# Half of the transposes around layer one taken from TensorE and given to VectorE, GpSimd and DMA

## What was changed

Behind the second batch norm, batches 0 to 7 go as before. Batches 8 to 15 are normed by GpSimd, turned in 32x32 blocks by VectorE, and moved to their places by DMA through DRAM; GpSimd adds them to X during the first pairs of L1. For the LSTM's result, batches 8 to 15 are turned by PE; batches 0 to 7 are finished in the first round of p = 4 and are turned in blocks by VectorE during the second, moved by DMA, and added to X by GpSimd. The parts of bias_w, before done by ScalarE, GpSimd and VectorE at the start of L2, are computed by GpSimd during the rounds of p = 4. At the start of L2 some operations change their order.

```diff
+            TURNED = 8
+            s_bt = sem(c, "bn2_blocks_turned")
+            s_bl = sem(c, "bn2_blocks_in_dram")
+            s_bm = sem(c, "bn2_blocks_moved")
+            s_bx = sem(c, "bn2_moved_rows_added")
+            n_turned = [nc.alloc_sbuf_tensor_at(f"bn2_turned_{k}", [P, BLOCKS, 2, P], f32, offset=at)
+                        for k, at in enumerate((G1_first_at, H_rows_at, H_rows_at + 8 * N, H_rows_at + 16 * N))]
+            n_raw = [nc.alloc_sbuf_tensor_at(f"bn2_moved_{k}", [P, BLOCKS, 2, P], f32, offset=PT_rows_at + 8 * N * k) for k in range(4)]
+            n_rows = [nc.dram_tensor(f"bn2_rows_{k}", (P, BLOCKS, 2 * P), f32, kind="Internal").ap() for k in range(4)]
+
+            def late_row(b):
+                return n_raw[(b - TURNED) // 2][:].rearrange("p a s x -> p (a s x)")[:, (b % 2) * N:(b % 2 + 1) * N]
+
+            def normed_late(b):
+                nc.gpsimd.tensor_scalar(late_row(b), H1[:, 0, b], bn_scale[:, C1:C1 + 1], bn_shift[:, C1:C1 + 1],
+                                        ALU.mult, ALU.add).then_inc(s_late, 1)
+
+            def blocks_turned(dve, b):
+                dve.wait_ge(s_late, b - TURNED + 1)
+                nc.vector.transpose(n_turned[(b - TURNED) // 2][:, :, b % 2].rearrange("p a (t i) -> p a t i", t=NT),
+                                    late_row(b).rearrange("p (t a j) -> p a t j", t=NT, a=BLOCKS)).then_inc(s_bt, 1)
+
+            @block.sync
+            def _(sp):
+                for k in range((B - TURNED) // 2):
+                    sp.wait_ge(s_bt, 2 * k + 2)
+                    sp.dma_start(n_rows[k], n_turned[k][:].rearrange("p b s x -> p b (s x)")).then_inc(s_bl, 16)
+                    sp.wait_ge(s_bl, 16 * (k + 1))
+                    for b in range(BLOCKS):
+                        sp.dma_start(n_raw[k][b * STREAM:(b + 1) * STREAM].rearrange("p a s x -> p a (s x)"),
+                                     n_rows[k][:, b].rearrange("(a p) x -> p a x", a=BLOCKS)).then_inc(s_bm, 16)
+                sp.wait_ge(s_bm, 16 * (B - TURNED) // 2 * BLOCKS)
...
                 normed(0)
                 normed(1)
                 power_out(1)
                 ln_std(act, ln, 0)
                 ln_apply(act, ln, 0, 0)
                 power_out(2)
-                normed(2)
                 ln_apply(act, ln, 1, 0)
                 ln_std(act, ln, 1)
                 power_out(3)
-                normed(3)
                 ln_apply(act, ln, 0, 1)
...
+                pool.wait_ge(s_sc, 8)
+                pool.wait_ge(s_y2, LATE)
+                for b in range(TURNED, B - 2):
+                    normed_late(b)
                 ln_split(pool, ln, 0, 0)
                 ln_split(pool, ln, 1, 0)
+                normed_late(B - 2)
+                normed_late(B - 1)
...
                 power_tile(3)
-                turned(2)
                 pe.wait_ge(s_jlo, NT)
                 pe.wait_ge(ln.ready[0], 2)
                 aggregate(bank[4][:], HN[0], AT).then_inc(s_a1, 1)
-                turned(3)
...
                 ln_rstd(dve, ln, 0)
                 add(1)
                 ln_stats(dve, ln, 1)
-                add(2)
+                blocks_turned(dve, 8)
                 ln_rstd(dve, ln, 1)
-                add(3)
+                blocks_turned(dve, 9)
+                blocks_turned(dve, 10)
...
-                all_pairs(act, pair)
+                act.wait_ge(s_bl, 16)
+                pair(0, True, 3)
+                act.wait_ge(s_bl, 16 * 2)
+                pair(1, False, 3)
+                act.wait_ge(s_bl, 16 * 4)
+                with act.Fori(0, PAIRS - 5) as j:
+                    pair(j + 2, False, 3)
+                for left in (2, 1, 0):
+                    pair(PAIRS - 1 - left, False, left)
...
-                ln_split_all(pool, ln, s_a1)
+                def moved_add(b):
+                    pool.wait_ge(s_bm, 16 * BLOCKS * ((b - TURNED) // 2 + 1))
+                    xb = X[:, b].rearrange("p t (a j) -> p t a j", a=BLOCKS)
+                    rows_b = n_raw[(b - TURNED) // 2][:, :, b % 2].rearrange("p a (t j) -> p t a j", t=NT)
+                    nc.gpsimd.tensor_tensor(xb, rows_b, xb, ALU.add).then_inc(s_bx, 1)
+
+                ln_split(pool, ln, 0, 1, s_a1, 1)
+                ln_split(pool, ln, 1, 1, s_a1, 2)
+                for b in range(8, 12):
+                    moved_add(b)
+                ln_split(pool, ln, 0, 2, s_a1, 3)
+                ln_split(pool, ln, 1, 2, s_a1, 4)
+                for b in range(12, B):
+                    moved_add(b)
+                ln_split(pool, ln, 0, 3, s_a1, 5)
+                with pool.Fori(0, PAIRS - 4) as q:
+                    ln_split(pool, ln, 1, q + 3, s_a1, 2 * q + 6)
+                    ln_split(pool, ln, 0, q + 4, s_a1, 2 * q + 7)
+                ln_split(pool, ln, 1, PAIRS - 1, s_a1, 2 * PAIRS - 2)
+                pool.wait_ge(s_bx, B - TURNED)
...
                 agg1_lo(0, 0, 4)
+                blocks_turned(dve, 11)
+                blocks_turned(dve, 12)
                 agg1_lo(0, 1)
-                all_pairs(dve, pair)
+                dve.wait_ge(s_late, B - TURNED)
+                pair(0, True, 3)
+                for b in range(13, B):
+                    blocks_turned(dve, b)
+                pair(1, False, 3)
+                dve.wait_ge(s_bx, B - TURNED)
+                with dve.Fori(0, PAIRS - 5) as j:
+                    pair(j + 2, False, 3)
+                for left in (2, 1, 0):
+                    pair(PAIRS - 1 - left, False, left)
...
-        H_BANK = (0, 1, 2, 3, 4, 5, 3, 6, 7, 4, 5, 3, 6, 7, 6, 7)
-        H_EARLY = 6
+        H_BANK = {8: 0, 9: 1, 10: 2, 11: 3, 12: 4, 13: 5, 14: 3, 15: 6}
+        H_FIRST, H_EARLY = 8, 4
...
+            EARLY = B // 2
+            e_turned = nc.alloc_sbuf_tensor_at("early_turned", [P, BLOCKS, 2, P], f32, offset=HN_at)
+            e_raw = [nc.alloc_sbuf_tensor_at(f"early_moved_{n}", [P, BLOCKS, 2, P], f32, offset=at)
+                     for n, at in enumerate((HN_at + 4 * 2 * N, XN_at))]
+            e_rows = [nc.dram_tensor(f"early_rows_{n}", (P, BLOCKS, 2 * P), f32, kind="Internal").ap() for n in range(2)]
+            s_b = sem(c, "bias_parts_ready")
+            bias_w = nc.alloc_sbuf_tensor_at("bias_w", [P, NT, KI, D], f32, offset=bias_at)
+            scaled_R = nc.alloc_sbuf_tensor_at("scaled_R", [P, NT, KI, D], f32, offset=WihT_at + 4 * SKIPS * GATES * D)
+            R_of = C.rearrange("p (o k) c d -> p k o c d", k=KB)[:, :, :, 1]
+            s_et = sem(c, "early_blocks_turned")
+            s_el = sem(c, "early_blocks_in_dram")
+            s_em = sem(c, "early_blocks_moved")
+            s_ex = sem(c, "early_x_added")
...
+            @block.sync
+            def _(sp):
+                for k in range(EARLY // 2):
+                    sp.wait_ge(s_et, 2 * k + 2)
+                    if k >= 2:
+                        sp.wait_ge(s_em, 16 * BLOCKS * (k - 1))
+                    sp.dma_start(e_rows[k % 2], e_turned[:].rearrange("p b s x -> p b (s x)")).then_inc(s_el, 16)
+                    sp.wait_ge(s_el, 16 * (k + 1))
+                    if k == 1:
+                        sp.wait_ge(s_mp, STEPS)
+                    if k >= 2:
+                        sp.wait_ge(s_ex, 2 * (k - 1))
+                    for b in range(BLOCKS):
+                        sp.dma_start(e_raw[k % 2][b * STREAM:(b + 1) * STREAM].rearrange("p a s x -> p a (s x)"),
+                                     e_rows[k % 2][:, b].rearrange("(a p) x -> p a x", a=BLOCKS)).then_inc(s_em, 16)
+                sp.wait_ge(s_em, 16 * BLOCKS * (EARLY // 2))
+
             @block.gpsimd
             def _(pool):
+                def early_add(b):
+                    pool.wait_ge(s_em, 16 * BLOCKS * (b // 2 + 1))
+                    xb = X[:, b].rearrange("p t (a j) -> p t a j", a=BLOCKS)
+                    rows_b = e_raw[b // 2 % 2][:, :, b % 2].rearrange("p a (t j) -> p t a j", t=NT)
+                    nc.gpsimd.tensor_tensor(xb, rows_b, xb, ALU.add).then_inc(s_ex, 1)
+
+                def bias_part(part):
+                    if part == 0:
+                        for s in range(2):
+                            pool.wait_ge(s_mm[s], spans[-1].gates0)
+                        pool.wait_ge(s_scaled, KB)
+                        pool.wait_ge(s_p2c, 2)
+                    if part in (1, 3):
+                        pool.wait_ge(s_b, part)
+                    for t in range(NT):
+                        if part == 0:
+                            last = nc.gpsimd.tensor_scalar(bias_w[:, t], R_of[:, 2], p2[:, t:t + 1], None, ALU.mult)
+                        elif part == 1:
+                            last = nc.gpsimd.tensor_tensor(bias_w[:, t], bias_w[:, t], R_of[:, 0], ALU.add)
+                        elif part == 2:
+                            last = nc.gpsimd.tensor_scalar(scaled_R[:, t], R_of[:, 1], p1[:, t:t + 1], None, ALU.mult)
+                        else:
```

(145 more changed lines are left out.)

## The computation

```
h = relu(layernorm(x));  x = x + L0(h, adj)
h = relu(layernorm(x));  x = x + L1(h, adj)
h = relu(layernorm(x));  x = x + L2(h, adj)
h = relu(layernorm(x));  x = x + L3(h, adj)

L0: out = relu(batchnorm((A_hat @ h) @ W1.T + b1)) @ W2.T + b2;  batchnorm(out)
L1: h = relu(adj @ (h @ Wg0 + bg0));  h = relu(adj @ (h @ Wg1 + bg1))
    for p in 1..4: an LSTM over windows of p rows replaces every p-th row of h
L2: h = h @ fc.T + fcb, then 8 steps
    h = h + dt * (sigmoid(alpha) * 0.5 * (adj @ h - h) + h @ w_eff - h + h0)
L3: three graph convolutions with adj * adj
```

## Baseline

| what | value |
| --- | --- |
| profiled execution's time | 1140.94 us |
| its span | 1139.2 us |
| PE busy | 1123.2 us, 99% |
| DVE busy | 672.6 us, 59% |
| ACT busy | 556.4 us, 49% |
| POOL busy | 411.3 us, 36% |
| chain that ended last, PE's share | 69% |
| granted PE clock | 0.997 |

### One profiled run, no edit

The page is one execution under the profiler, slowest core; times in us unless marked ns, Lnnn a source line. Parts: engine busy times, 40 slices in busy tenths (PEclk is TensorE's granted clock), DMA queues, the critical chain, the costliest instruction groups (busy, mean ns, idle before and its releaser), DMA issues.

```text
span 1139.2 us, 15637 instructions
## 1 busy us (share of the span) xinstructions
PE 1123.2 (99%) x5296; PEld 929.5 (82%) x5296; DVE 672.6 (59%) x1522; ACT 556.4 (49%) x1028; POOL 411.3 (36%) x439
## 2 busy tenths in 40 slices
PE   9999999999999999999999999999999999999998
PEld 7874588877878778787888989888888888888887
DVE  7767867765566777778654545545444544544333
ACT  6878755537877667666322223322334514424222
POOL 4863132288758997506520222214300101011000
PEclk8999999999999999999999999999999999999999
DMA  6300000000000000001111101001010021021011
GB/s 217 135 1 0 1 1 0 0 1 1 1 0 1 1 1 1 1 1 43 32 37 38 37 28 37 18 29 33 1 37 21 17 75 35 8 68 37 21 54 38
DMA packets 32858, 31.56 MB, mean 28 GB/s; under 512 B 3617, under 2 KB 26914, under 8 KB 31906
## 3 DMA queue, kind: packets, MB, share of 16 engines
q1 hardware_dynamic: 32658, 30.82, 8.2%
q10 hardware_dynamic: 144, 0.02, 0.0%
HBM read 19.29 MB, written 11.54 MB: 27 GB/s over the span
## 4 chain that ended last, share of the span: by engine, by line
PE 69%; DVE 5%; ACT 2%; issue 0%; POOL 0%; POOLq 0%; DVEq 0%; ACTq 0%
PE bank L56 20%; PE bank L58 20%; PE bank L57 20%; PE bank L1563 3%; PE bank L1565 3%; PE bank L1564 3%; ACT lstm_tanh L1344 1%; DVE H L1386 1%; ACT lstm_gate_g L1339 1%; DVE bank L1378 0%; DVE lstm_cell L1380 0%; DVE bank L1386 0%; DVE lstm_hs_lo L1393 0%; DVE lstm_hs_hi L1391 0%; DVE lstm_cell L1373 0%
## 5 line engine op out<-in xcount | busy, mean ns | idle before, releaser
L191 POOL CAST HN_hi<-XN 128x512 fp32r<-128x512 f32 x62 | 37.9, 612 | 492.6 <-ACT XN L183 361.9
L1339 ACT ACTIVATE bank<-bank,lstm_bias 128x512 f32<-128x512 f32 (+2 forms) x164 | 105.6, 646 | 40.2 <-PE bank L58 38.9
L183 ACT ACTIVATE XN<-X,shift,rstd 128x128 f32<-128x128 f32 (+1 forms) x256 | 105.0, 483 | 4.9 <-DVE shift L175 4.2
L193 POOL TENSOR_TENSOR HN_lo<-XN,HN_hi 128x512 fp32r<-128x512 f32 x62 | 80.3, 1296 | 5.0
L56 PE MATMUL bank<-lstm_x_hi,WihT_hi 128*128 128x512 f32 (+2 forms) x190 | 75.2, 396 | 2.3 <-DVE lstm_hs_lo L1393 1.6
L1222 POOL TENSOR_TENSOR lstm_x_lo<-H,lstm_x_hi 128x512 fp32r<-128x512 f32 (+2 forms) x55 | 75.0, 1364 | 4.5
L58 PE MATMUL bank<-lstm_x_hi,WihT_lo 128*128 128x512 f32 (+2 forms) x190 | 73.4, 386 | 0.0
L57 PE MATMUL bank<-lstm_x_lo,WihT_hi 128*128 128x512 f32 (+2 forms) x190 | 73.0, 384 | 0.0
L2152 DVE SCALAR_TENSOR_TENSOR H_lo<-bank,H_hi 128x512 fp32r<-128x512 f32 x64 | 44.3, 692 | 38.6 <-ACT H_hi L2074 38.0
L1808 DVE TENSOR_TENSOR H<-bank,bias_w 128x384 f32<-128x384 f32 x64 | 35.5, 555 | 47.5 <-PE bank L1565 47.2
L1656 ACT ACTIVATE Z_hi<-H 128x512 fp32r<-128x512 f32 x16 | 10.1, 633 | 109.2 <-DVE H L1808 109.2
(11 more groups left out here) (330 smaller groups left out, 3343.6 us busy)
## 6 DMA issues: line engine op xcount, KB each, us to landing
block_rows<-H SPq DMA_DIRECT2D x14, 256.0 KB, 2.0
H<-block_rows SPq DMA_DIRECT2D x56, 64.0 KB, 2.0
block_rows<-S3T SPq DMA_DIRECT2D x14, 256.0 KB, 2.0
S_moved<-block_rows SPq DMA_DIRECT2D x56, 64.0 KB, 2.0
X<-x_dram SPq DMA_DIRECT2D x3, 1024.0 KB, 9.5
out_dram<-X SPq DMA_DIRECT2D x12, 256.0 KB, 2.3
H<-adj_dram SPq DMA_DIRECT2D x4, 256.0 KB, 4.4
AT_raw<-adjT_dram SPq DMA_DIRECT2D x1, 1024.0 KB, 7.8
```

What stands on the lines that cost most here:

```text
L183: last = nc.scalar.activation(XN[s][:, t], X[:, bass.ds(2 * of + s, 1), t].rearrange("p a f -> p (a f)"), ACT.Relu, bias=shift[:, s, t:t + ...
L193: eng.tensor_tensor(HN[s][1][:], XN[s][:], as_f32(HN[s][0][:]), ALU.subtract).then_inc(ln.ready[s], 1)
L1339: nc.scalar.activation(out[:, 0:w.cc(i)], bank[4 * s + g][:, 0:w.cc(i)], ACT.Tanh if g == G_ else ACT.Sigmoid, bias=lstm_bias[:, 4 * (w.p ...
```

## Forecast, written ahead of the run

TensorE, busy 99% of the span, bounds the kernel where the change acts. 7.0 us of transposes plus 1.7 us of waits make 8.7; less 0.5 to 1 given back, about 8 us net: 1134.8 us, between 1131.5 and 1138.5.

## Timing with the edit

New time over old: 0.9936, so faster.

The changed kernel took 1134.43 us (median of 4 runs, 1133.82 to 1135.72) against 1141.82 us before in the same session. The ratio is 0.9936 with a 95% interval of 0.9922 to 0.9949: 0.64% faster, about 7.3 us. Layer one and layer two are L1 and L2 of the reference, its second and third layer.

What follows compares the result with a forecast made beforehand.

Steps and rivals of the forecast that it cites:

- 64 transposes less on TensorE: Behind the second batch norm and at the LSTM's result: 64 of 128 PE transposes go, about 7.0 us won.
- The waits at the start of layer two: PE's waits for DVE H (1.4 us) and HN_lo (1.0 us): 1.7 us of 2.4 counted as won.
- The step that was mis-sized: VectorE block transposes, two in one LSTM step or three between layer one's first pairs: 0.5 to 1 us given back.
- The way to 1147 us: GpSimd takes about 4 us per norm, XN's split and layer one start some 12 us late; slower in all: 0.06.
- the bound of 1.3 us in the sum: GpSimd's six norms ahead of XN's first split: at most 1.3 us each, ending about 130.3 us, before XN at 131.98.
- The way to 1138 us: Smaller form of the slower way: VectorE late in layer one's first pairs gives 1138 us; no chance of its own.
- The moves through DRAM: DMA moves of the block-turned batches: more than 10 us to land.

Runs made afterwards that it cites:

- the batch norm part alone: Kernel before with only the diff's parts ahead of the LSTM, its result turned and bias summed as before: 1139.96 us against 1141.26 us, ratio 0.9991.

## Looking back

### Why the prediction was right

The time was forecast as 1134.8 us and measured as 1134.43 us. The mechanism held; two of its sizes were off in opposite directions, and part of the closeness is luck. The forecast took 8.0 us off 1142.75 us; the gain measured is 7.3 us, from 1141.82 us.

**The main cause: 64 transposes less on TensorE.** TensorE is busy 99% of the kernel's span, and the transposes stood between matmuls without a gap, so each was worth its pitch and not its recorded length: 273 ns are recorded, but sixteen take 1.7 us, 0.11 us each. The prediction put 64 of them at 7.0 us. With 64 unread transposes put back, and all the moved work left where the change puts it, the kernel took 1142.15 us against 1141.26 us before the change: the whole gain of 7.3 us was gone. By PE's timeline, 32 of them cost 3.57 us behind the batch norm (forecast: 3.5) and 32 cost 2.89 us at the LSTM's end (forecast: 3.5), where they fill a 0.4 us wait: 6.46 us together. Another 1.65 us of the loss came in layer one, where a wait of 0.8 us came in and the clock fell to half for a while; that isn't the transposes' own time. On the recorded length: the Trainium skill, "TensorE: Matmul & The Clock Gate", Part 4: PE-mode transpose, gives about 275 ns for a 128x128 bf16 transpose in one kernel's context; the trace, with fp32 data, has 273 ns. An estimate that takes that figure as the price comes to 17.6 us for 64, 2.4 times what the whole change brought.

**The waits at the start of layer two.** TensorE waited there for HN_lo, the low part of the first normed rows, and for the first H of the layer, 2.4 us in all. The prediction counted 1.7 us of it as won, since work leaves VectorE and GpSimd there. The wait for HN_lo fell from 1.0 to 0.4 us and the wait of 1.4 us for H is gone. With them the stretch from the LSTM's end to the layer's groups gained 4.30 us, 0.8 more than the 3.5 forecast for its transposes, and the rest of the kernel 1.66 us: about 2.5 us. This term was too small by about 0.7 us, and by more if the transposes are counted at the 2.89 us that they cost when put back. With the bias sums put back at the layer's start, the wait for H was 0.9 us again and the time from there to the end 1.2 us longer, so most of that 1.66 us hung on them.

**What is given back.** The step that was mis-sized: "where two stand in one step, and where three stand between the first pairs of layer one, I give 0.5 to 1 us back". It speaks of VectorE's new block transposes. The eight inside the LSTM cost nothing that shows: TensorE's waits for the LSTM's state are 2.7 us before and after. Three in a row between the first pairs cost 1.85 us of TensorE's time, and the layer as a whole 2.31 us. With the same three moved to where VectorE had waited 1.3 us for ScalarE, the wait fell to 0.2 us, the stretch through layer one and the LSTM to 371.46 us against 371.36 us before the change, and the kernel took 1132.04 us. VectorE's share of busy time there (65% from 151 to 156 us in the trace before the change, 91% from 157 to 165 us) doesn't give the cost; what counts is which operation stands behind the inserted one and how soon TensorE needs it. Here it was AG_lo, the low part of an aggregated product. TensorE stood still for AG_lo from 156.96 us; VectorE was free for it at 156.3 us and takes 0.65 us, so that there was no room at all for 1.9 us of transposes.

**The ways to a longer time.** The way to 1147 us asked for about 4 us for each norm of a batch on GpSimd, and so for a late start of layer one. They take 0.78 us, below the bound of 1.3 us in the sum; the six ahead of the first split ended at 129.3 us, 5.0 us before the split began, which waited for ScalarE's XN. The way to 1138 us, VectorE late in the first pairs of layer one, did come, but its 2.31 us were outweighed. The moves through DRAM were forecast to be in time; GpSimd waited 26.7 us in all for them, and no wait of TensorE is put down to the adds behind them.

**The sum, as forecast and as measured.** Forecast: 7.0 + 1.7 - 0.7 = 8.0 us. By the marks: 3.90 + 4.30 + 1.66 - 2.31 = 7.55 us; by the timed runs 7.3 us. The gains were larger by 1.2 us and the loss by 1.6. The marks don't count what lies ahead of the change, where the changed kernel, its one dip of the clock left aside, and all its variants were 0.45 to 1.1 us later than the one profile of the kernel before; whether the change costs that stays open.

### What to carry to other kernels

On an engine that is never idle, price what is removed by the distance between starts in the timeline, not by its recorded duration. Moved work is free only where the engine that receives it would have waited: find the gaps in its own timeline, put into each no more than it holds, and no row of pieces that outlasts it ahead of an operation that the bound engine waits for next; that order alone was worth 1.6 to 2.4 us here. When two profiled spans don't differ as the timed runs do, cut both at the same instructions before reading any of the difference as the change's.

### What the runs showed of the hardware

A wait of TensorE of 1.8 to 1.9 us was followed in some executions by about 3 us at half clock, and in others by none, at the same place in the program. In layer one, behind the wait for AG_lo, the clock fell to 0.50 in two of the four profiled kernels that had this wait (the batch norm part alone, and the 64 transposes put back) and stayed at 1.00 in the other two. Behind the wait of 1.8 us that all six have near 87 us, it fell in one of the six, where the tile behind it took 5.37 instead of 3.67 us. So such a wait can cost much of its own length again (1.7 us at 87 us, 1.2 us in layer one with the batch norm part alone, against kernels whose clock stayed up there). The times vary with the clock: of ten runs of the batch norm part alone, the three at a mean granted clock of 0.994 to 0.996 took 1141.14 to 1141.39 us, the seven at 0.997 took 1139.35 to 1140.60 us. That TensorE's activity releases the throttle, and its lack brings it back, is told by the Trainium skill, "TensorE: Matmul & The Clock Gate", Part 1: The HAM clock gate; the traces agree in that every fall to 0.50 seen here came behind a wait or in the first 20 us. They don't show why the same wait is followed by a fall in one execution and not in another.
